# Nine groups of batches in place of eight, two batches in the first and the last, and one order per engine for the whole program

### What does this kernel compute?

```
x = x + gate * attention(modulate(layernorm(x)))   # layer 0: 16 heads of 64, 128 x 128 scores each
x = x + gate * mlp(modulate(layernorm(x)))         #          128 -> 512 -> 128, exact gelu
x = x + proj(attention(film(rmsnorm(x))))          # layer 1: one head of 128
x = x + mlp(film(rmsnorm(x)))
x = x + gate * attention(modulate(layernorm(x)))   # layer 2: 16 heads of 8
x = x + gate * mlp(modulate(layernorm(x)))
s = [x, (sum_features(x) != 0) * cond] @ W_self.T + b_self
for d in (0, 1):                                   # layer 3: graph attention over the first 20 tokens
    s_out += attention(s, first 20 rows of s, mask and bias from the 128 x 20 x 11 integer labels)
x = x + relu(s + s_out)
```

### Which lines change?

The number of batches of a group becomes a list, `SIZES`. The step lists of the back and the end depend on it (fewer rounds and fewer units for two batches), and so do the widths of nearly all operands: a product that was 512 columns wide is 256 wide in the first and the last group. Each of the 36 stages (9 fronts A to I, 9 mids J to R, 9 backs S to Z and a, 9 ends b to j) has a letter of its own, and one string per engine orders all of them. Counts of semaphores become sums over the groups before. SP follows DVE's string in place of a written list. In layer 3 the right half of `W_self` times the conditioning vectors is one narrow product per group (n columns), done with the transposes of the label sums; DVE writes `qx` from it and adds `qx` when it takes the result of `self3` out of the bank.

```diff
-NG = B // G
+SIZES = (2, 4, 4, 4, 4, 4, 4, 4, 2)
+NG = len(SIZES)
+BASE = [sum(SIZES[:g]) for g in range(NG + 1)]
...
-def back_steps():
+def back_steps(size):
...
-    for s in range(2 * G + 1):
+    for s in range(2 * size + 1):
...
-def end_steps():
+def end_steps(size):
+    units = S4 * size // 2
...
-    for s in range(NU3 + 5):
+    for s in range(units + 5):
...
-NPIECES = 12
-PIECES = [(0, e, 20) for e in range(0, G * NK3, 20)] + [(1, e, 16) for e in range(0, D, 16)]
-EDGE_EVERY = 3
+PIECES = [[(0, e, 20) for e in range(0, n * NK3, 20)] + [(1, e, 16) for e in range(0, D, 16)] for n in SIZES]
+EDGE_EVERY = [3 if n == G else 2 for n in SIZES]
...
 ORDERS = {
-    "head": {
+    "all": {
         "PE": (
-            "AAAAAAAAAAAAAAAAAAAAAAAAAAAAAAAAAAAAAAAAAAAAAAAAAAAAAAAAAAAAAAAAAAAAAAAAAAAQAQUUQQQQUQQQQQQQQQUQUQQU"
+            "AAAAAAAAAAAAAAAAAAAAAAAAAAAAAAAAAAAAAAAAAAAAAAAAAAAAAAAAAAAAAAAAAAAAAABBBBABBAABAABBABBBABBBBBBBBABBBAB"
...
             def store(P, g):
                 sp.wait_ge(*P.drained("y3"))
-                sp.dma_start(group(out, g), x_out[:, :, :]).then_inc(x_stored, 16)
+                sp.dma_start(group(out, g), x_out[:, 0:P.n, :]).then_inc(x_stored, 16)
...
+            def front(P, g):
+                for what, _, _, _ in STEPS[P.letter]:
+                    if what == "unit" and g + 2 < NG:
+                        sp.wait_ge(*fz_ready.nth(g + 1, 0))
+                        load_norm(g + 2)
+                    yield
...
             def linear(P, result, terms, after=()):
                 banks_free(P, drained=after, empty=[result])
                 for i, (w, a) in enumerate(terms):
-                    ins = pe.matmul(P.bank(result)[:, :], w, a, start=(i == 0), stop=(i == len(terms) - 1))
+                    ins = pe.matmul(P.result(result), w, a[:, 0:P.t], start=(i == 0), stop=(i == len(terms) - 1))
...
                     if what == "qk":
+                        if c == 0 and g:
+
+                            pe.wait_ge(*plan.view(FRONTS[g - 1], g - 1).drained("ln0"))
...
                         for i in range(2):
-                            ins = pe.transpose(P.bank("adj")[:, i * G * NK3:(i + 1) * G * NK3], edge1[:, i, :], ident[0:G * NK3, 0:G * NK3])
+                            pe.transpose(P.bank("adj")[:, i * ne:(i + 1) * ne], edge1[0:ne, i, :], ident[0:ne, 0:ne])
+
+                        ins = pe.matmul(P.bank("adj")[:, 2 * ne:2 * ne + P.n], w3[:, 1, :], condT[:, 1, P.base:P.base + P.n], start=True, stop=True)
...
-                        linear(P, "self3", [(w3[:, 0, :], x3T[:, :]), (w3[:, 1, :], qx)], after=["sum3"])
+                        linear(P, "self3", [(w3[:, 0, :], x3T[:, :])])
...
+                    if p == 0 and g:
+
+                        dve.wait_ge(*bias_ready.nth(g - 1, 0))
...
-                        biased(P, "self3", sT[:, :], ROW["L3_cond_b_self"])
+                        c = ROW["L3_cond_b_self"]
+                        dve.wait_ge(*P.drained("sum3"))
+                        dve.wait_ge(*P.full("self3"))
+                        dve.scalar_tensor_tensor(sT[:, 0:P.t], P.result("self3"), col[:, c:c + 1], qx[:, 0:P.t], ALU.add,
+                                                 ALU.add).then_inc(P.free_sem("self3"), 1)
```

More of the change, by code:

```diff
@@ L54 @@
 NP = 4
-NJ = 2 * G
 NU3 = 2 * S4
@@ L153, in end_steps @@
     return steps
[L159 to L169, removed]
@@ L326, in __init__ @@
-        for b in range(8):
-            banks.dealt[b] += turns * self.per[b]
-    def view(self, letter, turn):
-        return View(self, letter, turn)
+        self.at, dealt = {}, [0] * 8
+        went = dict.fromkeys(starts, 0)
+        for p, x in enumerate(order):
+            for r in STEPS[x][went[x]].begins:
+                b = min(free_from, key=lambda b: free_from[b])
+                assert free_from[b] < p, (p, x, r)
+                free_from[b] = ends[x, r]
+                self.at[x, r] = (b, dealt[b])
+                dealt[b] += 1
+            went[x] += 1
@@ L588, in build, with batches, halves, units2 @@
         x_stored = sem("x_stored")
+        def batches(n):
+            return n
+        def halves(n):
+            return n // 2
+        def units2(n):
+            return S4 * n
+        def units3(n):
+            return S4 * n // 2
+        def pieces(n):
+            return n + D // 16
+        def end_links(n):
+            return END_LINKS + units3(n)
         fmod_ready = count("fmod_ready", 1)
@@ L643, in strip, with run @@
             return slice(32 * (u % S4), 32 * (u % S4) + 32)
+        def run(name, prologue, front, mid, back, last):
+            prologue()
+            streams = {}
+            for letters, stream in ((FRONTS, front), (MIDS, mid), (BACKS, back), (ENDS, last)):
+                streams.update({letter: stream(plan.view(letter, g), g) for g, letter in enumerate(letters)})
+            weave(plan.orders["DVE" if name == "SP" else name], streams)
         block = ctx.enter_context(nc.Block())
@@ new lines, in _, with mid @@
+            load_norm(1)
+            def front(P, g):
[4 more added lines that the diff above has]
+                    yield
+            def mid(P, g):
+                for what, _, _, _ in STEPS[P.letter]:
+                    if what == "back" and g + 1 < NG:
+                        sp.wait_ge(*P.drained("z0"))
+                        load_res(g + 1)
+                    yield
@@ new lines, in back, with last @@
+            def back(P, g):
+                for i in range(len(STEPS[P.letter])):
+                    if i == edge_last(g) and g + 1 < NG:
+                        sp.wait_ge(*adj_summed.nth(g, len(PIECES[g]) - 1))
+                        load_edges(g + 1)
+                    yield
+            def last(P, g):
+                for what, _, _, _ in STEPS[P.letter]:
+                    if what == "y3":
+                        store(P, g)
+                    yield
+            run("SP", lambda: None, front, mid, back, last)
```

588 lines of the change are left out of this document (277 added, 311 removed).

### What does the profiler show before the change?

How to read it: one execution, slowest core, us unless ns; L and a number is a source line. 1 busy time by engine, 2 the same in 40 slices (tenths; PEclk the granted TensorE clock), 3 DMA queues, 4 the chain that set the end, 5 groups by cost and what they waited for, 6 DMA issues and landing times.

```text
span 1239.0 us, 24134 instructions
## 1 busy us (share of the span) xinstructions
PE 1110.0 (90%) x8411; PEld 748.2 (60%) x8411; DVE 879.8 (71%) x2510; ACT 772.8 (62%) x2888; POOL 434.2 (35%) x599
## 2 busy tenths in 40 slices
PE   5889989989999999999999999998989977879865
PEld 4655755665567656775667656765666545646533
DVE  3456656775888688987799688877786478656655
ACT  1646557874688648873787468863866546726622
POOL 1322323332254333541445225432453234214313
PEclk9999999999999999999999999998979998886695
DMA  8000000001000100000000100010000100010000
GB/s 246 2 10 10 10 1 1 10 10 31 1 10 10 31 10 10 1 28 20 9 3 11 39 1 10 2 31 9 10 2 1 38 1 1 1 38 1 1 9 9
DMA packets 21822, 20.98 MB, mean 17 GB/s; under 512 B 1143, under 2 KB 20296, under 8 KB 21448
## 3 DMA queue, kind: packets, MB, share of 16 engines
q1 hardware_dynamic: 18536, 15.26, 4.4%
q10 hardware_dynamic: 3168, 4.19, 1.1%
HBM read 17.35 MB, written 2.10 MB: 16 GB/s over the span
## 4 chain that ended last, share of the span: by engine, by line
PE 63%; DVE 24%; ACT 7%; POOL 3%; issue 2%; DMA 1%; POOLq 0%; DVEq 0%; ACTq 0%
PE bank L1017 9%; PE bank L1036 7%; PE bank L1024 6%; PE bank L1142 5%; PE bank L1041 4%; PE bank L1074 4%; PE bank L1084 4%; PE bank L1150 3%; PE bank L1059 3%; PE bank L1068 3%; PE bank L1011 3%; PE bank L1232 2%; ACT prob_space L947 2%; PE bank L1221 2%; ACT fprobs L883 2%
## 5 line engine op out<-in xcount | busy, mean ns | idle before, releaser
L771 POOL TENSOR_TENSOR fprobs<-fprobs,frinv 128x512 f32<-128x512 f32 x128 | 132.4, 1039 | 282.5 <-DVE frinv L1327 282.2
L883 ACT ACTIVATE fprobs<-bank,fnegmax 128x128 f32<-128x128 f32 x512 | 180.8, 385 | 63.3 <-DVE fnegmax L1322 63.2
L947 ACT ACTIVATE prob_space<-bank,negmax 128x128 f32<-128x128 f32 x512 | 180.7, 380 | 22.2 <-DVE negmax L1451 21.9
L1017 PE MATMUL bank<-fhT,w_qkv 128*128 128x512 f32 x256 | 124.2, 607 | 1.6 <-DVE edge L1521 0.8
L883 ACT ACTIVATION_READ_ACCUMULATOR fprobs<-bank,fnegmax 128x1 f32 x512 | 115.6, 226 | 0.0
L947 ACT ACTIVATION_READ_ACCUMULATOR prob_space<-bank,negmax 128x1 f32 x512 | 113.4, 222 | 0.0
L1322 DVE TENSOR_REDUCE fnegmax<-bank 128x4 f32<-128x512 f32 x128 | 82.1, 682 | 43.7 <-PE bank L1059 43.7
L744 POOL TENSOR_TENSOR rstd<-veps,half 128x4 f32<-128x4 f32 x40 | 40.8, 1019 | 204.5 <-DVE veps L1284 184.3
L1451 DVE TENSOR_REDUCE negmax<-bank 128x4 f32<-128x512 f32 x128 | 82.3, 684 | 31.8 <-PE bank L1142 31.6
L889 ACT ACTIVATE fprobsT<-bank 128x512 f32<-128x512 f32 x128 | 74.4, 602 | 48.6 <-PE bank L1068 48.6
L1150 PE MATMUL bank<-ident,prob_space 128*128 128x128 f32 x512 | 86.3, 300 | 7.6 <-ACT prob_space L947 4.1
(11 more groups left out here) (193 smaller groups left out, 2499.0 us busy)
## 6 DMA issues: line engine op xcount, KB each, us to landing
adj<-in_mask_BxSxSx_ik SPq DMA_DIRECT2D x8, 440.0 KB
adj<-in_mask_BxSxSx_ik SPq DMA_DIRECT2D x32, 110.0 KB
x_norm<-in_x SPq DMA_DIRECT2D x8, 256.0 KB, 2.9
x_res<-in_x SPq DMA_DIRECT2D x8, 256.0 KB, 2.9
out<-x_out SPq DMA_DIRECT2D x8, 256.0 KB, 2.3
w_qkv<-in_L_cond_W_qkv ACTq DMA_DIRECT2D x1, 1536.0 KB, 7.0
prob_space<-in_w_mod SPq DMA_DIRECT2D x1, 1024.0 KB
w_up<-in_w_up ACTq DMA_DIRECT2D x1, 768.0 KB, 12.7
```

Source lines behind the costliest of these rows:

```text
L771: pool.tensor_tensor(p, p, wide(frinv[:, u, :], D), ALU.mult).then_inc(fnormed.sem, 1)
L883: ins = act.activation(fprobs[:, u % NP, b, :], P.bank(("S", u))[:, tok(b)], ACT.Exp, bias=fnegmax[:, u, b:b + 1], accum_out=frsum[:, u, b ...
L947: ins = act.activation(probs[:, u % NP, i, :], P.bank(("A", u))[:, tok(i)], ACT.Exp, bias=negmax[:, u, i:i + 1], accum_out=rsum[:, u, i:i ...
L1017: ins = pe.matmul(P.bank(result)[:, :], w, a, start=(i == 0), stop=(i == len(terms) - 1))
```

### What were the times without the change?

| | |
|---|---|
| time, median of 3 runs | 1239.77 us (1237.17 to 1240.85) |
| the profiled execution's own time | 1240.78 us |
| its span | 1239.0 us, 24134 instructions |
| busy, PE / PEld / DVE / ACT / POOL | 1110.0 / 748.2 / 879.8 / 772.8 / 434.2 us |
| share of the span, PE / DVE / ACT / POOL | 90 / 71 / 62 / 35% |
| chain that ended last, PE / DVE / ACT / POOL | 63 / 24 / 7 / 3% |

### Did it help?

The edit saved 4.2% of the run time.

The changed kernel takes 1187.01 us (median of 4 runs, 1186.66 to 1190.9) against 1240.31 us: a ratio of 0.9576, with a 95% interval of 0.9542 to 0.961, or 53 us less. The forecast was 1204. The experiments show that the forecast came near it with a wrong reason: groups of two batches alone gained nothing, and the new interleaving (the order in which each engine takes the steps of the stages) made most of the gain.

A forecast was written before the change was run, and what follows sets the result against it. The prediction took the steady part to be bound by PE (96% busy) and the ends by chains; stretch terms summed to 1207.2 us, 1203.3 after layer 3's saving, 1204 as measured time, range 1168 to 1238 (likeliest case 1188 to 1222).

The forecast's parts named there:

- first front: First front alone, two batches: 28.5 us of PE work plus 7 us of waits for its softmax, 35.5 us.
- filling: Stretch where fronts, mids and a back start up: 163.5 us of work at the old factor 1.122, 183.5 us.
- middle, with layer 3's -3.9: Steady part: 641 us of work at the old factor 1.039, 665.8 us, less 3.9 for the self3 edit.
- last front: Last front (two batches) beside a mid, back and end: 101.5 us of work at the old factor 1.148, 116.6 us.
- mid of two, back and end of four: Stretch after the last front: old 108.2 us, less 8 for a moved turn and 8 for half a mid, 92 us.
- back of two, end of four: Last stretch but one: old 92.3 us less 30.8 for two fewer batches in the last back, taken as 62 us.
- So the ninth group adds no work on PE by itself: Whole kernel: halving a product halves its PE cost, so the sum of PE's work stays what it was.
- the fourth rival: Filling and last front run at the steady factor 1.039: 25 us less, 1179 us; chance 0.18.
- the first rival: The new, non-repeating order costs more than it saves: middle at factor 1.148, 1274 us; chance 0.13.
- 4.9 less: Layer 3 in PE-bound stretches: dropping self3's second term saves 4.9 us, less 1 for the narrow product replacing it.
- The end of four: Rival: the four-batch end holds the two-batch back at 92.3 us, total 1234; chance 0.14 shared with a cold first group.
- The first group went cold: Rival: PE's clock falls to 1.2 GHz for the first front's 28.5 us, total 1232; chance 0.14 shared with the held-up back.

The follow-up runs named there:

- joined9: The changed kernel with its nine groups (two batches in the first and last) but the old interleaving of the kernel before: 1238.61 us.
- joined8: The changed kernel's code with eight groups of four and the old interleaving, so only the self3 edit and unrolled plan differ from the kernel before: 1229.24 us.
- order8: The changed kernel with eight groups of four and an interleaving found by a search for shorter waits: 1173.33 us.
- order9: The changed kernel with only its four orders altered, same nine groups, to an interleaving found by a search for shorter waits: 1172.92 us.
- order8c: Eight groups of four as in order8, with the search continued and orders with little slack penalised: 1161.21 us.
- order9c: The changed kernel's nine groups with an interleaving searched in the same way as order8c: 1161.37 us.

### Why the prediction came out as it did

**The sum.** Its terms answer to joined9, and 1238.6 stands against 1204:

| term | forecast | joined9 | changed kernel |
|---|---|---|---|
| prologue | 22.3 | 21.0 | 20.9 |
| first front | 35.5 | 40.8 | 34.2 |
| filling | 183.5 | 183.4 | 148.5 |
| middle, with layer 3's -3.9 | 661.9 | 661.9 | 637.7 |
| last front | 116.6 | 131.8 | 167.6 |
| mid of two, back and end of four | 92 | 102.4 | 82.3 |
| back of two, end of four | 62 | 69.0 | 64.3 |
| end of two | 29.5 | 28.4 | 29.7 |

That the changed kernel lies in the range is luck: the sum was 35 us too low for the kernel that it priced, and the interleaving, most of which it left out, took off 52, so 1204 became 1187. (The last column has other mixtures of stages in its rows, as said above.)

Filling, middle and last end were right for the old interleaving. Four steps failed.

First front, "28.5 of work" and "Halving a product halves its cost on PE". The loss is 6.0 us, near the forecast of 7, but PE's work is 36.28 x 0.96 = 35 us. From one `o` to the next a round took 6.85 us in the kernel before, so half would be 3.43; in joined9 it took 4.03, with PE busy at the full clock throughout both, and 0.6 us in each of 8 rounds is 4.8. Before, then joined9:

```profile
48.88 1.12 PE L1084 MATMUL bank<-fattnT,w_out 128*128 128x512 f32 x2
55.73 1.12 PE L1084 MATMUL bank<-fattnT,w_out 128*128 128x512 f32 x2
```

```profile
42.38 0.70 PE L1103 MATMUL bank<-fattnT,w_out 128*128 128x256 f32 x2
46.41 0.70 PE L1103 MATMUL bank<-fattnT,w_out 128*128 128x256 f32 x2
```

Last front, "101.5 at 1.148": 131.8, a factor of 1.30. A front of two batches has as many steps as one of four, so the factor of four batches did not carry over; the row's loss is 26.7 us where it was 21.4, and its work 105.

"108.2 - 8 - 8": 102.4. The moved turn is not in joined9, and the half mid gave 5.8 us.

"92.3 - 30.8" for the back of two: 69.0. From its first scores (1149.70) to its output projection (1194.54) the last back took 44.8 us, not 31, and for 11.4 of these `hT` was ready and its product stood behind the end's steps.

"So the ninth group adds no work on PE by itself" was wrong for the same reason as the first step: busy time times clock is 1062 us in joined9 and 1051 in joined8, and the other two pairs have 11 and 8 us more of PE's busy time.

**The gain.** The forecast took it from halved ends. By joined9 against joined8 these cost 9.4 us, and by order8 against order9 and order8c against order9c they are worth nothing. It came from the interleaving, 51.6 us between joined9 and the changed kernel. By the medians the steps from the kernel before are 12 us off (self3 and the unrolled plan), 9 on (the sizes) and 52 off (the interleaving, with which self3 is worth more). That is the fourth rival, "the order closes gaps as well", which I gave 0.18 and priced for filling and last front alone. It closed the filling's loss (22.7 to 2.4) and a third of that behind the last `o` (98 to 66), and left the last front's (21.4 to 25.0) open. The argument against it in the first rival, that the filling loses "because there are few streams", fell: the waits of the filling were a matter of order.

**Layer 3.** "4.9 less", and part of 3.2 in the last end: 15 to 17 us in the new order, 12 at most in the old. The sum counted the product in PE's stretches and a wait in the last end alone; with the new order five ends would have waited, 7.0 us in all.

**The rivals.** The costly order did not come: the middle has a factor of 637.70 / 623.49 = 1.02, not 1.148. The end of four did not hold the back of two in the changed kernel (64.3 us, forecast 62; its last back took 35.9 us). In the old order it did, for 11.4 us, by the place of its steps in PE's list. The first group went cold for 3.40 us only. Of the signs named, three missed: the end of the first `o` (75.9 us for 58), the length of the last back (35.9 for 31) and the clock, which fell once in the first 60 us. By the prediction's own words this last one is a sign that it is wrong. The others held: a PE share of 98% in the middle, 176 us left, 2.48 us in the last end.

### What carries over to other kernels?

Where many independent streams share engines that work in order, price the interleaving apart from the sizes: keep one, change the other. Here, halving the groups that run alone moved their work elsewhere, made it longer by some 10 us on PE and kept most of their waits, while another product between a result's producer and its reader removed a wait. A forecast that adds stretches with their old factors assumes the old order, and should say so.

### What did the runs show of the hardware?

In the last back of the changed kernel PE stayed at 1.2 GHz for 20.50 us while it was busy for 18.20 of them, so a high busy share does not mean the full clock; the clock fell at the end of a wait of 2.34 us (1111.57). The same steps with idle products between them ran at 2.4 GHz. Eleven such products in the waits of order8c's last end raised its clock from 0.62 to 0.96 and shortened it from 43.70 to 38.90 us.
